# First query projection placed between the transposes of an attention's input, and a layer norm split into groups of three and two chunks

## What was changed

The first query projection needs columns 0 to 311 alone, which lie in chunks 0 to 2. In both places it now runs after the copies of three chunks; the transposes of chunks 3 and 4 follow it. The key projection of the first columns waits for the copy of chunk 3, the third projection for chunk 4's. Ahead of the first attention TensorE also waits for all of `mp` to be emptied. For the second place, VectorE takes moments and normalises chunks 0 to 2 as one group, with the merge of chunk 3 between, then chunks 3 and 4 as another; ScalarE takes two square roots instead of one; the stage moves to banks 0 to 4; and four matmuls of 512 columns, whose results are overwritten, stand ahead of the ninth matmul of `last`.

```diff
-for c in (3, 4):
-    turned_when_normal("yT", N1, 1, c)
-stage_out(pe, "yT")
-def attention(a, srcT, early):
+stage_out(pe, "yT", 3)
+def rest_of(stage, src, n):
+    for c in (3, 4):
+        turned_when_normal(stage, src, n, c)
+def attention(a, srcT, early, rest=None):
...
     for n in range(4):
+        if n == 1 and rest:
+            rest_of(*rest)
+            stage_out(pe, rest[0], 4)
+        if n == 2 and rest:
+            stage_out(pe, rest[0])
         projection(0, n)
...
-attention(0, T1, early_ao)
+stage_out(pe, "mp")
+attention(0, T1, early_ao, ("yT", N1, 1))
...
         b = take_bank("last", 2 * c + q)
+        if 2 * c + q == 8:
+            for _ in range(4):
+                pe.matmul(bank(b, P, D), onesf[0:NP, :], rows[:, 0, :], start=True, stop=True)
...
-rows_to_cols("xnT1", N2, lambda c: pe.wait_ge(ln_out, 3 * NC + c + 1))
-stage_out(pe, "xnT1")
+for c in range(3):
+    turned_when_normal("xnT1", N2, 3, c)
+stage_out(pe, "xnT1", 3)
...
-attention(1 + l, T1 if l == 0 else T2, early_out)
+attention(1 + l, T1 if l == 0 else T2, early_out, None if l else ("xnT1", N2, 3))
...
-deviation(3)
-cols_out("xnT1", T1)
+for part in (range(3), range(3, NC)):
+    deviations(3, part)
+    for c in part:
+        chunk_cols_out("xnT1", T1, c)
...
-for c in range(NC):        # the merge of chunk c, now merged(c)
...
-    i_ = chunk_stats(xres, c)
-link(i_)
-layer_norm(3, xres, N2)
+for c in range(3):
+    merged(c)
+    i_ = chunk_stats(xres, c)
+link(i_)
+part_moments(range(3))
+merged(3)
+part_normal(3, xres, N2, range(3))
+chunk_stats(xres, 3)
+merged(4)
+link(chunk_stats(xres, 4))
+part_moments(range(3, NC))
+part_normal(3, xres, N2, range(3, NC))
```

More of the change, by code:

```diff
@@ L88 @@
 ORDER = ["xnT0", "hp", "mq", "mk", "mv", "cntR", "mkv", "mks", "mM", "mz", "agg", staggered("mp", "yT"),
-         6, staggered("ao", "tT"), "gate0", "rank", "last", "xnT1", 6, "wo0", "nk", "ffa0", "ffb0", "nq", "nks", "nz",
+         6, staggered("ao", "tT"), "gate0", "rank", "last", 0, "xnT1", 6, "wo0", "nk", "ffa0", "ffb0", "nq", "nks", "nz",
          6, "wo1", "nv", "nkv", "ffa1", "ffb1", "nM", [("np", 0)], "gN", [("np", c) for c in range(1, NC)], "zT", "gate1", "b2", "h1a", "pb", "h1b", "o1"]
@@ L1112, in deviation, with deviations @@
                 act.activation(small[0:NP, 40:45], small[0:NP, 30:35], ACT.Sqrt).then_inc(ln_sd, NC)
+            def deviations(n, part):
+                act.wait_ge(ln_var, NC * n + part.stop)
+                act.activation(small[0:NP, 40 + part.start:40 + part.stop], small[0:NP, 30 + part.start:30 + part.stop],
+                               ACT.Sqrt).then_inc(ln_sd, len(part))
             def chunk_deviation(n, c):
@@ L1730, in _, with merged @@
                         ve.tensor_tensor(ys, bank(4, P, D // 2), eb2[par], ALU.add).then_inc(M["yv"], 1)
-            for c in range(NC):
+            def merged(c):
                 ve.wait_ge(x_gathered, c + 1)
@@ L1738, in _, with part_moments, part_normal @@
                 ve.wait_ge(freed_v, freed_count("v", POS["last", 2 * c + 1]))
+            def part_moments(part):
+                for c in part:
+                    i_ = ve.bn_aggr(small[0:NP, 50 + 2 * c:52 + 2 * c], small[0:NP, 6 * c:6 * c + 6])
+                link(i_)
+                mv = small[0:NP, 50:60].rearrange("p (c t) -> p c t", t=2)
+                ve.tensor_scalar(small[0:NP, 30 + part.start:30 + part.stop], mv[:, part.start:part.stop, 1], EPS, None,
+                                 ALU.add).then_inc(ln_var, len(part))
+            def part_normal(n, src, dst, part):
+                ve.wait_ge(ln_sd, NC * n + part.stop)
+                link(ve.reciprocal(small[0:NP, 60 + part.start:60 + part.stop], small[0:NP, 40 + part.start:40 + part.stop]))
+                for c in part:
+                    ve.tensor_scalar(dst[:, c, :], src[:, c, :], small[0:NP, 50 + 2 * c:51 + 2 * c],
+                                     small[0:NP, 60 + c:61 + c], ALU.subtract, ALU.mult).then_inc(ln_out, 1)
+            for c in range(3):
+                merged(c)
                 i_ = chunk_stats(xres, c)
             link(i_)
-            layer_norm(3, xres, N2)
+            part_moments(range(3))
[6 more added lines that the diff above has]
+            part_normal(3, xres, N2, range(3, NC))
             def batch_norm(n, g, beta):
```

## The computation

```python
xn = _layernorm(x)
x = x + _L0_gnn_ref(xn, ...) + _L0_mix_ref(xn[None], ...)[0]
x = x + _L0_ffn_ref(_layernorm(x)[None], ...)[0]   # dense 8-head attention, then 8 experts (top 1)
xn = _layernorm(x)
x = x + _L1_gnn_ref(xn, edge_index, ...) + _L1_mix_ref(xn[None], ...)[0]   # two masked attentions
x = x + _L1_ffn_ref(_layernorm(x)[None], ...)[0]
```

## The kernel as it stood

| what | before |
|---|---|
| median of three runs | 1174.29 us |
| profiled execution | 1174.49 us (span 1172.9 us) |
| TensorE matmul busy | 1093.0 us, 93% of the span |
| VectorE busy | 555.4 us, 47% |
| ScalarE busy | 369.8 us, 32% |
| TensorE's share of the chain that ended last | 83% |
| mean granted TensorE clock | 0.979 of full speed |

### Profiler output for the unedited kernel

One profiled execution on the slowest core, in us unless ns is written; L12 is line 12 of the kernel. 1 busy time (PEld: TensorE's weight loads), 2 busy tenths in 40 slices (PEclk: granted clock), 3 DMA queues, 4 the chain that ended last, 5 costly groups with the idle time before them and its releaser, 6 DMA issues.

```text
span 1172.9 us, 20280 instructions
## 1 busy us (share of the span) xinstructions
PE 1093.0 (93%) x7319; PEld 739.8 (63%) x7320; DVE 555.4 (47%) x1385; ACT 369.8 (32%) x930; POOL 128.6 (11%) x192
## 2 busy tenths in 40 slices
PE   3888999999999879999998779999999999999998
PEld 2577746457777465455554468778577777855664
DVE  7888766735446431111111145444333555587650
ACT  1111312035555212211222235555014555412530
POOL 1012380020000230110110440000000000001000
PEclk9999999999999959999999989999999999999999
DMA  4100374100000179900499770000111000000001
GB/s 129 37 1 2 89 187 192 61 18 27 28 10 1 54 286 369 391 15 18 180 410 400 288 268 28 20 10 28 37 66 52 28 28 1 1 36 0 1 0 44
DMA packets 19100, 112.72 MB, mean 96 GB/s; under 512 B 4871, under 2 KB 6648, under 8 KB 14942
## 3 DMA queue, kind: packets, MB, share of 16 engines
q1 hardware_dynamic: 13560, 100.95, 23.0%
q0 software_dynamic: 5472, 10.83, 3.5%
HBM read 102.78 MB, written 8.98 MB: 95 GB/s over the span
## 4 chain that ended last, share of the span: by engine, by line
PE 83%; DVE 6%; DMA 6%; issue 3%; ACT 2%; DVEq 1%; SPq 0%; ACTq 0%
PE psum L613 11%; PE psum L793 9%; PE psum L971 7%; PE psum L952 6%; PE psum L816 6%; PE psum L847 5%; PE psum L798 5%; DMA arena<-in_moe_b 5%; PE psum L829 5%; PE psum L680 4%; PE psum L1087 3%; PE psum L992 3%; PE psum L1065 3%; PE psum L631 3%; PE psum L752 2%
## 5 line engine op out<-in xcount | busy, mean ns | idle before, releaser
L613 PE MATMUL psum<-arena 128*125 128x512 f32 x320 | 143.7, 606 | 2.6 <-DVE arena L1594 1.9
L1183 ACT ACTIVATE arena<-arena,small 125x625 f32<-125x625 f32 x120 | 97.0, 809 | 90.2 <-DVE small L1574 90.2
L793 PE MATMUL psum<-arena 128*128 128x313 f32 (+1 forms) x384 | 110.7, 439 | 2.1 <-ACT arena L1101 0.7
L613 PEld LDWEIGHTS psum<-arena 128*125 128x125 f32 x320 | 60.5, 192 | 77.7 <-issue 72.5
L1258 ACT ACTIVATE arena<-psum,cols 128x64 f32<-128x64 f32 x224 | 47.3, 359 | 192.5 <-PE psum L958 172.8
L952 PE MATMUL psum<-arena 128*64 128x512 f32 x448 | 101.9, 609 | 5.8 <-DMA arena<-in_moeW 5.4
L971 PE MATMUL psum<-arena 128*64 128x256 f32 x896 | 101.5, 385 | 3.6 <-DMA arena<-in_moe_b 3.6
L793 PEld LDWEIGHTS psum<-arena 128*128 128x128 f32 x384 | 71.4, 192 | 30.5 <-issue 2.2
L1574 DVE CUSTOM_DVE_ANT_0 arena<-psum,cnt_adj 125x625 f32<-125x625 f32 x80 | 61.5, 806 | 58.5 <-PE psum L816 58.5
L971 PEld LDWEIGHTS psum<-arena 128*64 128x64 f32 x896 | 64.4, 139 | 36.8 <-ACT arena L1258 5.4
L1191 ACT ACTIVATE arena<-psum 125x500 f32<-125x500 f32 x120 | 63.7, 583 | 72.9 <-PE psum L829 72.9
(11 more groups left out here) (290 smaller groups left out, 1382.7 us busy)
## 6 DMA issues: line engine op xcount, KB each, us to landing
arena<-in_moeW SPq DMA_DIRECT2D x16, 4096.0 KB, 19.0
arena<-in_att SPq DMA_DIRECT2D x36, 256.0 KB, 2.7
arena<-in_l1W SPq DMA_DIRECT2D x2, 2048.0 KB, 10.6
token_rows<-arena POOLq DMA_DIRECT2D x19, 128.0 KB, 5.2
rows<-in_rows SPq DMA_DIRECT2D x1, 2240.0 KB
expert_rows<-arena POOLq DMA_DIRECT2D x17, 128.0 KB, 5.0
arena<-in_gnnWo SPq DMA_DIRECT2D x2, 1024.0 KB, 6.0
arena<-token_rows POOLq DMA_DIRECT2D x14, 128.0 KB, 7.8
```

Of the source, the lines that this page charges most:

```text
L613: mm = pe.matmul(bank(b, NP, D), srcT[:, k, c * NP:(c + 1) * NP], w[:, k, :], start=(k == 0), stop=(k == KC - 1))
L793: mm = pe.matmul(bank(b, P, width), aw[:, w, k, :], srcT[:, k, o:o + width], start=(k == 0), stop=(k == KC - 1))
L1183: act.activation(Sx[u % 3][h], Sx[u % 3][h], ACT.Exp, bias=small[0:NP, 80 + n:81 + n], scale=-1.0, accum_out=small[0:NP, 120 + n:121 + n]) ...
```

## Timing with the edit

The kernel needs nearly the same time, 0.43% less.

| what | before | after |
|---|---|---|
| median | 1174.29 us (17 runs, 1168.89 to 1182.5) | 1170.41 us (17 runs, 1165.12 to 1176.22) |
| ratio to before, 95% interval | | 0.9957 (0.9938 to 0.9977) |
| span of the profiled execution | 1172.9 us | 1170.0 us |
| mean granted TensorE clock | 0.979 | 0.980 |
| first attention: copy of chunk 2 to the first score matmul | 14.39 us | 10.99 us |

By the medians the change makes the kernel 3.9 us (0.33%) faster; the ratio in the table says 0.43%, with an interval from 0.23 to 0.62%. The last two lines of the table are differences of start times in the two timelines. The first place gives back 3.40 us; the second place gives nothing and is 0.76 us longer than before.

A forecast was written before the change was run, and what follows sets the result against it. TensorE was taken to set the time at both places, so earlier first scores reach the end whole: 3.5 plus 2.5 us, 6.0 us, less a little for new ScalarE waits, giving 1168.7 us, range 1166.8 to 1172.0.

The forecast's parts named there:

- 3.5 us from the first attention: First attention: first scores come near 256.6 instead of 260.2, saving 3.5 us if the clock stays up.
- 2.5 us from the second: Second attention: first scores estimated at 691.3 instead of 693.9, saving 2.5 us.
- the clock at the first attention: First attention: first projection starts near 246.4 instead of 249.85 and fills the idle time, about 2.1 us at full clock.
- the table load: First attention: the 1.28 us load, before the first emptying of a bank, holds the third projection to about 252.4.
- the first projection runs from about 680.1, partly at the lower clock: Second attention: transposes begin near 678.1 instead of 680.74; the projection from about 680.1 hides behind VectorE's second group.
- VectorE's part: Before the second attention: transposes begin near 678.1; VectorE's second group ends some 0.7 us later than the last chunk did.
- the four extra matmuls ... cost nothing: Before the second attention: the four extra matmuls fall into TensorE's 7.93 us of idle time and cost nothing.

## Review

### Why the prediction held in time, and where a step of it failed

The time forecast was 1168.7 us, between 1166.8 and 1172.0, most likely within 0.5% of before; it is 1170.41 us, 3.9 us less than before by the medians and 0.43% by the ratio. The sum behind it had two terms, 3.5 us from the first attention and 2.5 us from the second. The first was right, the second was not there.

That the time fell inside the range is in part luck. The two edited stretches together give 3.40 - 0.76 = 2.64 us, which would be 1171.65 us, near the range's upper end; the rest comes from parts that the change does not touch, and single runs of the change, 1165.12 to 1176.22 us, spread wider than the range.

**The main cause of the measured gain is the first attention.** There the first query projection moves into the time in which TensorE waited for the layer norms of the last two chunks. From the copy of chunk 2 to the first score matmul the trace shows 14.39 us before and 10.99 us after, 3.40 us less; in all seven profiles with this place changed it is 10.98 or 10.99 us. About half of the 3.40 us is the clock: the four projections took 10.37 us before, partly at the lower clock, and the same four take 8.69 us at the second attention at full clock, 1.68 us less. The other 1.7 us, an estimate by difference, is the overlap with the layer norms. With this place changed alone and the experts' exit left as it was, the same stretch was 10.99 us and the kernel took 1165.82 us against 1173.29 us for the kernel before on the same chip (ratio 0.9923, 0.9894 to 0.9952), so that no loss shows when the second place is left out. Why that time lies 7.5 us under the kernel before, and not 3.4, stays open.

**Step that held: the clock at the first attention.** The forecast took the first projection at full clock if it could start at once. It started 0.68 us after the matmuls before it and took 2.37 us; the granted clock was 1.00 from 232 to 264 us. Before, with idle times of 2.14 and 0.68 us ahead of it, the four projections had run in a stretch at a granted clock of 0.86.

**Step that held, smaller than forecast: the table load.** The load of the exponential's table was forecast to hold back the third projection, since ScalarE can empty the first bank only behind it. The load took 1.28 us at both places, and the third projection waited for the emptying: 0.12 us at the first attention, where the forecast's times leave about 0.5 us, and 0.41 us at the second. The Trainium skill, "ScalarE: Activation LUTs", section "What ACT_TABLE_LOAD costs", gives about 1283 ns for the load itself; the trace agrees, with 1.28 us. The Trainium skill adds there about 1380 ns of drain for every switch; the trace shows none, as ScalarE's next instruction starts 0.01 us after the load's end (250.45 us, after a load of 1.28 us from 249.16).

**Step that failed: "the first projection runs from about 680.1, partly at the lower clock", and with it the 2.5 us.** On the profile before, that is 10.2 us behind the last tile's bias addition, with 11.2 us from there to the first score, 21.4 us in all. Measured were 11.53 and 13.20 us, 24.73 us. VectorE's part came as forecast: the first transposes began 8.20 us behind the bias addition (forecast 8.2), and the second group was done 0.64 us later than the last chunk before (forecast 0.7). Two things went wrong:

- *A bank.* The change moves the transposed chunks to banks 0 to 4. Bank 2, chunk 2's, is the bank that the merge of chunk 4 empties last but one, and that merge stands on VectorE behind the normalising of the first group. So the chunk that was to come early waited for the last merge. The move of the banks was part of the change, and the forecast did not ask who empties each. Chunk 2's transpose waited 0.89 us for that merge. With chunk 2 in bank 0, which was free by then, the projection started 10.49 and 10.48 us behind the bias addition in two profiles, 1.04 us sooner.
- *The clock.* From the start of the first projection to the first score it took 13.20 us in the change, with the granted clock at 0.50 from 676 to 682 us. With more matmuls in TensorE's gaps, at clock 1.00 throughout, the same work took 10.32 us; with chunk 2 in the free bank, 10.57 us in one profile and 11.94 us in another. The low clock is thus worth 2.6 to 2.9 us here; the forecast's 11.2 us had left 0.6 us for it over the 10.57. Before, the lower clock lasted as long, 6.8 us in each case by the granted clock of the stretches, but lay over idle time and transposes. With the exit unchanged it lasted 10.2 us in another profile, so its length varies without any edit.

1.04 us and 2.63 us (13.20 less 10.57) are the 3.67 us between the change's exit stretch (24.73 us) and the best one seen (21.06 us).

**Step that held: "the four extra matmuls ... cost nothing".** The merges behind them did not wait, and the clock was 1.00 until 675 us. Without them the exit stretch was 25.20 us instead of 24.73, and 23.83 us instead of 21.06 or 22.42 with chunk 2 in the free bank, by one or two profiles each. In the change they did not carry the clock to the first projection: it fell ahead of it, after the wait for the bank.

What stays open: why the clock fell under the projection in one profile of the free-bank kernel and not in the other. The kernel is the same, the chip is another. The Trainium skill, "TensorE: Matmul & The Clock Gate", section "What's actually happening", says that the number of slow matmuls at a kernel's start varies from run to run of the same kernel. The two profiles show such a difference in the midst of a kernel: the same projection took 2.37 us in one and 3.96 us in the other.

### What to carry to other kernels

When a stage is cut in two so that its first part comes early, check for each buffer of the first part who releases it, and when: a rotation of banks that was harmless while everything was late can tie the early part to the last instructions of the late one. When work is moved into a gap, look at where TensorE's granted clock fell before, because the stretch at the lower clock can move with the work and land on it. Judge a change of some microseconds by its own stretch in the trace and then by many runs, since the time between two places that nobody touched can differ by more.

### What the runs showed of the hardware that had not been expected

- TensorE lost its full clock behind gaps that were all short. In the change it was idle ahead of the first projection three times, for 1.47, 0.89 and 0.68 us, and the granted clock then fell to 0.50. With all three gaps filled it stayed at 1.00; with the 0.89 us gone, in one of two profiles.
- A float32 matmul of 512 columns takes about 0.9 us at full clock: four took 3.70 us. The expectation for the run with six more of them had reckoned with half of that, the time of one of the two records that the trace shows for each.
- The experts' part, from the first score of the first attention to the last tile's bias addition, is the same code in all profiles and took 405.37 to 412.75 us (both in runs of the same kernel). Those 7.4 us stand beside 11.1 us between the change's fastest and slowest run, and are more than either place of the change gave. Between the two profiles TensorE's busy time differs by 4.6 us (385.58 and 390.19 us, for the same 2705 matmul records), so most of it is longer matmuls and the rest idle time; what brings that about stays open.
- The part behind the second attention's first scores came in two lengths, 479.0 to 479.1 us in six profiles and 480.7 us in two, the change's among them. In both of the longer ones the granted clock is 0.91 from 1080 to 1100 us, and 1.00 in the six others.
